# Two conditioned transformer layers on eight cores: another order at the ends and openings of the attentions, and another split of the PSUM banks between the two kinds of scores

### Which function is being tuned?

```python
def layer(x, c, ...):                      # x (8, 512, 288), c (8, 288)
    sh1, sc1, g1, sh2, sc2, g2 = split(silu(c) @ W_ada + b_ada, 6)
    h = norm(x) * (1 + sc1) + sh1          # layer 1: norm has a weight and a bias
    q, k, v = heads(h @ W_qkv + b_qkv, 16) # 16 heads of 18 channels
    p = softmax(q @ k.T * 18 ** -0.5)      # (512, 512) for each head
    x = x + g1 * ((p @ v) @ W_proj + b_proj)
    h = norm(x) * (1 + sc2) + sh2
    return x + g2 * (gelu(h @ W_fc1 + b_fc1) @ W_fc2 + b_fc2)   # width 1152

x = layer0(x, cond)    # gelu by tanh
x = layer1(x, cond)    # exact gelu
```

### What does the change do?

In the ends of the attentions, the fourth fc1 unit, its output and two gelu blocks move into the last slots; the last two fc1 units are taken out of PSUM through gelu and not as a copy; the last attention output is copied by VectorE and not by ScalarE; the first fc2 products come before the output projection, and fc2 of the two token tiles is interleaved. In the openings, the second "qk" unit comes ahead of the transposes of the second half, and projections, values and selections around slot 0 trade places. The maxima of the first group are transposed one slot earlier. An exponential whose result is thrown away is added before the second attention, two more selections go from VectorE to ScalarE, and the small layer-norm products of layer 1 go to GpSimd. The ring of "s1" and "mx" has two banks and not three, that of "s2" three and not two.

```diff
--- before.py
+++ after.py
@@ -66,7 +66,7 @@
 ADA_PARTS = (((0, 1), (2, 3, 4, 5)), ((0, 1), (2, 3), (4, 5)))
 
 
-SEL_BY_ACT = ((1, 0, 1, 0, 1, 1, 0, 1), (1, 0, 1, 0, 1, 1, 0, 1))
+SEL_BY_ACT = ((1, 0, 1, 0, 1, 1, 0, 1), (1, 0, 1, 1, 1, 1, 1, 1))
 
 
 def pair_heads(unit, tile, lp):
@@ -124,7 +124,7 @@
 
 def heads_steps(layer):
 
-    steps = [("qk", layer, 0, 2), ("tr", 0, layer, 1), ("qk_out", layer, 0, 2), ("qk", layer, 0, 0), ("mod", 0, layer, 1)]
+    steps = [("qk", layer, 0, 2), ("qk", layer, 0, 0), ("tr", 0, layer, 1), ("qk_out", layer, 0, 2), ("mod", 0, layer, 1)]
     steps += sel_steps(layer, 0, 2) + [("qk_out", layer, 0, 0), ("split", 0, layer, 1), ("qk", layer, 0, 1)]
     steps += sel_steps(layer, 0, 0) + [("qk_out", layer, 0, 1), ("v", layer, 0), ("v_out", layer, 0)]
     steps += [("qk", layer, 1, 2)] + sel_steps(layer, 0, 1) + [("qk_out", layer, 1, 2), ("v", layer, 1), ("v_out", layer, 1)]
@@ -133,9 +133,9 @@
 
 def first_half_rest(layer):
 
-    at = [(-10, ("qk", layer, 1, 1)), (-9, ("qk_out", layer, 1, 1)), (-7, ("sel", layer, 1, 4)),
-          (-4, ("v", layer, 2)), (-3, ("v_out", layer, 2)), (-2, ("v", layer, 3)), (-1, ("v_out", layer, 3)),
-          (1, ("qk", layer, 1, 0)), (2, ("qk_out", layer, 1, 0))]
+    at = [(-8, ("qk", layer, 1, 1)), (-5, ("v", layer, 2)), (-4, ("v_out", layer, 2)), (-4, ("qk_out", layer, 1, 1)),
+          (-3, ("v", layer, 3)), (-2, ("v_out", layer, 3)), (1, ("sel", layer, 1, 4)),
+          (3, ("qk", layer, 1, 0)), (4, ("qk_out", layer, 1, 0))]
     return at + [(PER_GROUP * g + PER_GROUP + 1, ("sel", layer, 1, e)) for g, e in enumerate((5, 6, 7, 3))]
 
 
@@ -147,6 +147,9 @@
           (13, ("tr", 1, layer, 0)), (14, ("mod", 1, layer, 0)), (16, ("split", 1, layer, 0))]
     for u in range(EARLY_FC1):
         at += [(18 + 2 * u, ("fc1", layer, 0, u)), (19 + 2 * u, ("fc1_out", layer, 0, u))]
+    end = NS - EARLY_AT
+    at += [(end, ("gelu", layer, c)) for c in range(2)]
+    at += [(end + 3, ("fc1", layer, 0, 3)), (end + 3, ("fc1_out", layer, 0, 3)), (end + 4, ("hsplit", layer, 0, 0))]
     return [(EARLY_AT + t, step) for t, step in at]
 
 
@@ -155,13 +158,11 @@
     def fc2(tt, *chunks):
         return [("fc2", layer, tt, c) for c in chunks]
 
-    steps = []
-    for u in range(EARLY_FC1, PAIRS):
-        steps += [("fc1", layer, 0, u), ("fc1_out", layer, 0, u)]
-    steps += [("tro", layer, 1), ("tro_hi", layer, 1), ("tro_lo", layer, 1), ("gelu", layer, 0)]
-    steps += [("proj", layer, 2), ("hsplit", layer, 0, 0), ("proj", layer, 3), ("hsplit", layer, 0, 1), ("x1", layer, 2),
-              ("stats", 1, layer, 2), ("x1", layer, 3), ("stats", 1, layer, 3), ("aggr", 1, layer, 1), ("hsplit", layer, 0, 2)]
-    steps += fc2(0, 0, 1, 2) + [("ln", 1, layer, 1)] + fc2(1, 0) + [("tr", 1, layer, 1)] + fc2(1, 1, 2)
+    steps = [("fc1", layer, 0, 4), ("fc1_out", layer, 0, 4)]
+    steps += [("tro", layer, 1), ("hsplit", layer, 0, 1), ("tro_hi", layer, 1), ("tro_lo", layer, 1)]
+    steps += fc2(0, 0) + [("proj", layer, 2), ("hsplit", layer, 0, 2), ("proj", layer, 3), ("x1", layer, 2)]
+    steps += [("stats", 1, layer, 2), ("x1", layer, 3), ("stats", 1, layer, 3), ("aggr", 1, layer, 1)]
+    steps += fc2(1, 0) + fc2(0, 1) + fc2(1, 1) + [("ln", 1, layer, 1), ("tr", 1, layer, 1)] + fc2(0, 2) + fc2(1, 2)
     steps += [("mod", 1, layer, 1), ("split", 1, layer, 1)]
     more = layer < LAYERS - 1
     steps.append(("x2", layer, 0))
@@ -177,7 +178,7 @@
         if u in (1, 2, 4):
             steps.append(("hsplit", layer, 1, u // 2))
     if more:
-        steps.append(("mod", 0, layer + 1, 0))
+        steps += [("exp_set",), ("mod", 0, layer + 1, 0)]
     steps += fc2(2, 0, 1, 2) + [("x2", layer, 2)]
     if more:
         steps += [("split", 0, layer + 1, 0), ("stats", 0, layer + 1, 2)]
@@ -197,7 +198,10 @@
         s = t + AHEAD
         if s < NS:
             at[t].append(("s1", layer, s))
-            if s % PER_GROUP == PER_GROUP - 1:
+
+            if s == PER_GROUP:
+                at[t] += [(kind, layer, 0) for kind in ("mx", "mx_hi", "mx_lo", "mx_out")]
+            elif s > PER_GROUP and s % PER_GROUP == PER_GROUP - 1:
                 for off, kind in zip((2, 2, 3, 3), ("mx", "mx_hi", "mx_lo", "mx_out")):
                     at[t + off].append((kind, layer, s // PER_GROUP))
     for n in range(BLOCKS):
@@ -230,7 +234,7 @@
     [(-14, ("ada_row", 0, 1)), (-13, ("ada_t", 0, 1)), (-12, ("ada_gate", 0, 2)), (-11, ("ada_gate", 0, 5)),
      (-11, ("b2_gate", 0)), (-10, ("ada_load", 1, 0)), (12, ("ada_row", 1, 0)), (13, ("ada_t", 1, 0)), (13, ("ada_load", 1, 1)),
      (20, ("ada_row", 1, 1)), (21, ("ada_gate", 1, 2)), (22, ("ada_t", 1, 1)), (21, ("ada_load", 1, 2)), (28, ("ada_row", 1, 2)),
-     (29, ("ada_gate", 1, 5)), (30, ("ada_t", 1, 2)), (31, ("b2_gate", 1))],
+     (29, ("ada_gate", 1, 5)), (30, ("ada_t", 1, 2)), (14, ("ada_ln", 0)), (31, ("ada_ln", 1)), (31, ("b2_gate", 1))],
     [])
 
 STEPS = schedule()
@@ -239,7 +243,7 @@
 
 
 NBANK = 8
-S1_BANKS, S2_BANKS, PV_BANK, LIN_BANKS = (0, 1, 2), (3, 4), 5, (6, 7)
+S1_BANKS, S2_BANKS, PV_BANK, LIN_BANKS = (0, 1), (2, 3, 4), 5, (6, 7)
 WIDE_BANKS = (6, 7, 0, 1, 2, 3, 4)
 BANK = {}
 
@@ -342,7 +346,7 @@
         ada_rows = hf[:, :, :].rearrange("p k n -> p (k n)")[:, 0:CREP]
         mod_a = sb("mod_a", (P, LAYERS, 2, 3))
         mod_b = sb("mod_b", (P, LAYERS, 2, 3))
-        mod_t = sb("mod_t", (P, 3))
+        mod_t = sb("mod_t", (P, 2, 3))
         ln_wb = sb("ln_wb", (P, 4, 3))
         gate = sb("gate", (P, LAYERS, 2, C))
         gate_b2 = sb("gate_b2", (P, LAYERS, C))
@@ -781,6 +785,10 @@
                 if kind == "ada_c":
                     act.wait_ge(cond_in, 32)
                     fn(csil[:, 1, :], csil[:, 0, :], ACT.Exp, scale=-1.0).then_inc(cond_exp, 1)
+                elif kind == "exp_set":
+
+                    act.wait_ge(cond_step, 3)
+                    fn(csil[:, 1, :], csil[:, 0, :], ACT.Exp, scale=-1.0)
                 elif kind == "ada_row":
                     layer, part = args
                     n = 32 * len(ADA_PARTS[layer][part])
@@ -878,7 +886,7 @@
                         else:
                             taken_out(act, "ada_row", 0, 1)
                     fn(probs[:, n % 2, t % GROUP, :], ps[:, :], ACT.Exp, scale=SCALE).then_inc(free, 1)
-                elif kind == "o_out":
+                elif kind == "o_out" and args[1] != 2 * GROUPS - 1:
                     layer, g = args
                     G = 2 * GROUPS * layer + g
                     ps, free = bank_filled(act, "pv", layer, g)
@@ -904,14 +912,13 @@
                             taken_out(act, "ada_row", 1, 2)
                     ps, free = bank_filled(act, "fc1", layer, h, u)
                     size = HALF * (min(2 * u + 2, FT) - 2 * u)
-                    fn(uf[:, TOK * u:TOK * u + size], ps[:, 0:size], gelu[layer] if h else ACT.Copy).then_inc(free, 1)
-                elif kind == "gelu" and args[1] == 0:
-                    layer, h = args
-                    for u in range(PAIRS):
-                        taken_out(act, "fc1", layer, h, u)
-                    for c in range(3):
-                        part = uf[:, 3 * HALF * c:3 * HALF * (c + 1)]
-                        fn(part, part, gelu[layer]).then_inc(gelu_done, 1)
+                    fn(uf[:, TOK * u:TOK * u + size], ps[:, 0:size], gelu[layer] if h or u >= EARLY_FC1 else ACT.Copy).then_inc(free, 1)
+                elif kind == "gelu":
+                    layer, c = args
+                    for u in range(3 * c // 2, (3 * c + 2) // 2 + 1):
+                        taken_out(act, "fc1", layer, 0, u)
+                    part = uf[:, 3 * HALF * c:3 * HALF * (c + 1)]
+                    fn(part, part, gelu[layer]).then_inc(gelu_done, 1)
 
         @block.vector
         def _(dve):
@@ -969,17 +976,6 @@
                         last = v.tensor_scalar(dst[0:3 * TAIL, layer, norm_of, 2:3], ps[0:3 * TAIL, 2 * P + 32 * j:2 * P + 32 * j + 1],
                                                float(which), None, ALU.add)
                     last.then_inc(free, 1)
-                    if layer == 1 and part != 1:
-
-                        norm_of = part // 2
-                        taken_out(dve, "ada_t", layer, part)
-                        dve.wait_ge(ln_in, 16 * 16)
-                        a, b = mod_a[:, layer, norm_of, :], mod_b[:, layer, norm_of, :]
-                        wait(dve, ada_step, 3 * norm_of)
-                        v.tensor_tensor(mod_t[:, :], a, ln_wb[:, 2 * norm_of + 1, :], ALU.mult).then_inc(ada_step, 1)
-                        dve.wait_ge(ada_step, 3 * norm_of + 1)
-                        v.tensor_tensor(b, b, mod_t[:, :], ALU.add).then_inc(ada_step, 1)
-                        v.tensor_tensor(a, a, ln_wb[:, 2 * norm_of, :], ALU.mult).then_inc(ada_step, 1)
                 elif kind == "w_split" and args == (0, W_QKV_TAIL):
                     split_tail(dve, v, *args)
                 elif kind == "stats":
```

(18 more changed lines are left out.)

### What did one profiled run look like?

The page is one execution under the profiler, slowest core; times in us unless marked ns, Lnnn a source line. Parts: engine busy times, 40 slices in busy tenths (PEclk is TensorE's granted clock), DMA queues, the critical chain, the costliest instruction groups (busy, mean ns, idle before and its releaser), DMA issues.

```text
span 321.7 us, 5584 instructions; the slowest of 8 cores (317.2 to 321.7 us)
## 1 busy us (share of the span) xinstructions
PE 267.2 (83%) x2003; PEld 205.7 (64%) x2003; DVE 192.0 (60%) x399; ACT 146.5 (46%) x287; POOL 106.5 (33%) x85
## 2 busy tenths in 40 slices
PE   0608989989799798796799977898999996978996
PEld 0208856865455575485789967685666664867896
DVE  6292654776855997401845646777888975118441
ACT  1212531366356565644314145257676756544130
POOL 5650006647872900200313000657991002003120
PEclk9999995799799999799899999999999999997999
DMA  6963002125542213000000000034200000000001
GB/s 141 282 135 87 3 1 82 28 91 124 144 138 49 55 39 88 3 2 1 0 2 0 2 0 1 2 93 109 97 3 2 3 4 1 2 0 0 19 20 39
DMA packets 11594, 15.20 MB, mean 47 GB/s; under 512 B 3168, under 2 KB 8772, under 8 KB 11568
## 3 DMA queue, kind: packets, MB, share of 16 engines
q1 hardware_dynamic: 11568, 14.85, 17.3%
HBM read 14.12 MB, written 0.59 MB: 46 GB/s over the span
## 4 chain that ended last, share of the span: by engine, by line
PE 51%; DVE 13%; issue 13%; POOL 11%; ACT 5%; DMA 4%; SPq 3%; POOLq 0%; DVEq 0%; ACTq 0%
PE ps L582 15%; PE ps L770 8%; PE ps L706 5%; PE ps L724 5%; PE ps L688 5%; POOL w_fc L1189 3%; DVE mx L1056 3%; PE ps L667 3%; PE ps L583 2%; POOL w_stage L1184 2%; PE ps L625 2%; DMA w_stage<-L_cond_b_qkv 2%; PE ps L668 2%; SPq L535 2%; DMA w_stage<-L_cond_fc_b 2%
## 5 line engine op out<-in xcount | busy, mean ns | idle before, releaser
L1056 DVE TENSOR_REDUCE mx<-ps 128x1 f32<-128x512 f32 x128 | 84.7, 685 | 31.7 <-PE ps L688 31.0
L880 ACT ACTIVATE probs<-ps 128x512 f32<-128x512 f32 x128 | 72.9, 590 | 46.4 <-PE ps L706 44.5
L706 PE MATMUL ps<-q_stack,k_stack 128*128 128x256 f32 x256 | 57.7, 311 | 3.8 <-ACT probs L880 3.2
L688 PE MATMUL ps<-k_stack,q_stack 128*128 128x512 f32 x128 | 53.9, 432 | 5.1 <-DVE mx L1056 3.7
L706 PEld LDWEIGHTS ps<-q_stack,k_stack 128*128 128x128 f32 x256 | 40.9, 192 | 19.4 <-ACT probs L880 9.1
L724 PE MATMUL ps<-probs,v_sb 128*32 128x256 f32 x512 | 36.0, 401 | 1.6 <-ACT probs L880 1.6
L770 PE MATMUL ps<-w_fc,hid 128*128 128x288 f32 x216 | 33.2, 313 | 2.2 <-DVE hid L1113 1.3
L770 PEld LDWEIGHTS ps<-w_fc,hid 128*128 128x128 f32 x216 | 31.4, 203 | 3.4 <-issue 1.4
L582 PE MATMUL ps<-hpost,w_fc 128*128 128x256 f32 x216 | 31.5, 287 | 1.6 <-DVE hpost L1024 1.6
L688 PEld LDWEIGHTS ps<-k_stack,q_stack 128*128 128x128 f32 x128 | 24.9, 196 | 10.9 <-DVE mx L1056 3.7
L582 PEld LDWEIGHTS ps<-hpost,w_fc 128*128 128x128 f32 x216 | 28.3, 191 | 3.7 <-DVE hpost L1024 2.1
(11 more groups left out here) (136 smaller groups left out, 424.8 us busy)
## 6 DMA issues: line engine op xcount, KB each, us to landing
w_stage<-L_cond_W_fc SPq DMA_DIRECT2D x4, 576.0 KB
w_stage<-L_cond_fc_w SPq DMA_DIRECT2D x4, 576.0 KB
uf<-L_cond_ada_w SPq DMA_DIRECT2D x3, 576.0 KB
probs<-L_cond_W_ada SPq DMA_DIRECT2D x2, 576.0 KB
q_stack<-hid SPq DMA_DIRECT2D x64, 2.0 KB
w_stage<-L_cond_W_qkv SPq DMA_DIRECT2D x2, 432.0 KB
residual<-x SPq DMA_DIRECT2D x2, 288.0 KB, 6.3
uf<-L_cond_W_ada SPq DMA_DIRECT2D x1, 576.0 KB
```

The source lines that it names most:

```text
L688: mm(ps[:, :], q_stack[:, i, p, q0:q0 + P], k_stack[:, p, :], start=True, stop=True).then_inc(done, 1)
L706: last = mm(ps[:, HALF * a:HALF * (a + 1)], k_stack[:, p, P * kt:P * (kt + 1)], q_stack[:, i, p, :], start=True, stop=True)
L880: fn(probs[:, n % 2, t % GROUP, :], ps[:, :], ACT.Exp, scale=SCALE).then_inc(free, 1)
L1056: v.tensor_reduce(mx[:, G % MX_RING, qt, 2 * pp + i:2 * pp + i + 1], ps[:, :], AX.X, ALU.max, negate=True).then_inc(free, 1)
```

### How fast was the old version?

| what | before |
|---|---|
| time, median of 3 (lowest to highest) | 321.92 us (321.84 to 324.41) |
| the profiled execution's own time | 323.57 us |
| span of its slowest core (range of all cores) | 321.7 us (317.2 to 321.7) |
| TensorE busy | 267.2 us, 83% |
| VectorE busy | 192.0 us, 60% |
| ScalarE busy | 146.5 us, 46% |
| GpSimd busy | 106.5 us, 33% |
| reductions of the maxima on VectorE | 128 of 685 ns, 84.7 us |
| exponentials on ScalarE | 128 of 590 ns, 72.9 us |

### Faster or slower?

New time over old: 1.005, so close to no change.

| | before | after |
|---|---|---|
| time, median | 323.58 us (9 runs) | 325.02 us (9 runs) |
| ratio, 95% interval | 1 | 1.005 (1.0027 to 1.0073) |
| span of the profiled slowest core | 321.7 us | 323.9 us |
| spans of all cores | 317.2 to 321.7 us | 321.4 to 323.9 us |

The kernel became about half a per cent slower. One of the nine executions of each kernel fell in a slower state (341.2 and 335.6 us), and the ratio is that of the others.

What follows compares the result with a forecast made beforehand. TensorE was taken as the bound, busy 267.2 of 321.7 us, with VectorE close behind in the attentions. Waits removed, 6.5 us, less 3 us lost, gave 3.5 us: 321.9 to 318.4 us, range 314.5 to 323.5 us.

Steps and rivals of the forecast that it cites:

- TensorE and VectorE bound the attentions together: Mid-attention, TensorE is the engine work queues for, busy 9.96 of 10 us; VectorE follows closely with 8.82 us.
- the smaller ring costs 3 us: In the attentions, two banks shared by maxima scores and transposed maxima leave VectorE one slot of slack: 3 us lost.
- The strongest way to the other side: In 16 groups, reduction and low part run in series, 0.6 us each, 10 us: 325.4 us; slower by over 1%: 0.18.
- the 3.7 us of waiting for reductions belonged to the ring of three: At the scores of the maxima, TensorE already waits 3.7 us with three banks; used beside the 3 us loss.
- the ends gain 3 us: Behind the attentions, fc2 products fill the projection's 3.5 us wait, gaining 2.5 us; waits for split hidden units lose 0.5 us.
- the openings gain 2 us: At the openings, first selections wait 5.5 us in eight waits for low parts; moving "qk" forward hides perhaps 2 us.
- a third bank for the transposed scores gains 1.5 us: At the transposed scores, a third bank takes 1.5 of the 3.2 us of waiting for the exponential.

### Why was the prediction wrong?

The forecast was 318.4 us, 3.5 us less than the 321.9 us of the kernel before: 6.5 us of waits taken out at the ends and openings, 3 us put in by the smaller ring. Measured beside each other, the changed kernel took 325.0 us and the kernel before 323.6 us.

The main cause of the measured outcome is the new dealing of the PSUM banks. The transposed maxima take a turn in the ring of the scores of the maxima, and that ring now has two banks. With everything else of the change kept and the old rings put back (three banks for the scores of the maxima, two for the transposed scores) the kernel took 310.9 us, 0.962 of the kernel before; with the rings as changed it took 325.0 us, 1.005 of it. The rings cost about 14 us, and the rest of the change gains about 12 us. Both sides were forecast too small, the loss by 11 us and the gain by 6 us.

- **That TensorE and VectorE bound the attentions together: right.** In a stretch of 10 us of the second attention they were busy 9.96 and 8.82 us before; in one after, 8.76 and 6.86 us. With fewer banks between them both stood idle, waiting for each other.
- **That the smaller ring costs 3 us: wrong, and this is the step that failed.** The 3 us stood beside three numbers, the 3.7 us of waiting for reductions before, the 1.38 us of a selection and the 0.40 us of the low part of the maxima on VectorE, but were not worked out from them. The cost is 14 us. What has to be counted is not how long VectorE works on the maxima but how long they hold a bank: 1.9 us from the transpose on TensorE over ScalarE's high part to VectorE's low part. In that time the ring of two has one bank left, so reduction, low part and next scores run one behind the other, and TensorE waited 9.1 us in ten places for the low part, against 1.1 us before. With a bank of their own for the transposed maxima, two for the scores and two for the transposed scores, the kernel took 313.5 us, and that wait was gone: 11 of the 14 us. With the maxima moved into the ring of the transposed scores it took 318.0 us, and those waited 8.0 us instead.
- **The strongest way to the other side, which was named: the right mechanism, but its time is luck.** It had reduction and low part run one behind the other, 0.6 us for each of 16 groups, 10 us in all, which gave 325.4 us, 3.5 us more than before. That is close to the 325.0 us measured only because two misses nearly cancel and the kernel before took 323.6 and not 321.9 us: the loss was 14 and not 10 us, the gain 12 and not 6.5 us. In the trace after, the ten waits were 0.9 us each. It was given a chance of 0.18, and the only ground to be found for that is the 3.7 us of waiting with three banks, which told little of two.
- **That the 3.7 us of waiting for reductions belonged to the ring of three: wrong.** These waits had another cause. Six instructions on 128 x 3 elements on VectorE, part of the layer norm of layer 1, were held up to 2.66 us while GpSimd ran instructions on up to 128 x 1152 elements. With those six on GpSimd and nothing else changed, the waits fell from between 2.8 and 4.2 us to 0.2 us on every core, and the kernel took 317.6 us, 0.983 of the kernel before. The forecast put this part of the change at nothing, and it brings 5.6 us. The Trainium skill, SBUF — State Buffer, "Who interferes with whom", says that VectorE's second input and GpSimd share one pair of ports under an exclusive lock, so that an instruction with two SBUF inputs waits for a whole GpSimd instruction that reads SBUF. The trace agrees: the product that began 0.13 us after GpSimd's ended with it, after 2.55 us, where one that did not have to wait took 0.16 us.
- **That the ends gain 3 us: right in kind, too small.** In the profile after, the wait of the projection fell from 3.5 to 1.1 us and that of fc2 from 1.3 us to none. The kernel with the ends and the six instructions changed, old rings kept, took 0.966 of the kernel before, against 0.983 with the six alone: about 5 us for the ends. The whole tail behind the second attention shrank from 39.3 to 36.4 us.
- **That the openings gain 2 us: near in size, but not where it was put.** The openings on top of the ends led from 0.966 to 0.962, about 1.5 us by ratios whose intervals overlap; in the traces the stretch between the attentions shrank from 55.6 to 52.7 us. The forecast took the gain from 5.5 us that the selections wait for a low part. The profile names no releaser for those 5.5 us ("issue"). After, 3.2 us of them were left, 1.4 us of waiting for a low part stood at the same selections and 2.2 us at projections, so these waits moved and did not shrink. What shrank between the attentions is the wait of transposes for VectorE's normalised rows, from 2.3 us with the ends and the six instructions alone to 0.7 us with the openings too, the same on every core.
- **That a third bank for the transposed scores gains 1.5 us: not seen as time.** With all of the change but the old rings, the waits for the exponential were 2.0 to 2.8 us on the eight cores; with the third bank they were 0.5 to 1.4 us. So the waits shrank about as forecast. The rings as a whole lost, and no run gave that ring a third bank without taking one from elsewhere.

How the end gained is to be seen in the timeline after, behind the second attention (start, us, engine, line; L774 is fc2, L586 the projection):

```profile
293.97 1.44 PE L774 MATMUL ps<-w_fc,hid 128*128 128x288 f32 x9
...
294.53 0.37 ACT L902 ACTIVATE hpost<-ps 96x256 fp32r<-96x256 f32 x1
294.74 0.69 DVE L1088 TENSOR_TENSOR hpost<-ps,hpost 128x512 fp32r<-128x512 f32 x1 [0.98 <-ACT hpost L900]
...
295.98 1.02 PE L586 MATMUL ps<-w_proj,hpost 128*128 128x288 f32 x6 [0.57 <-DVE hpost L1088]
```

and in that of the kernel before on core 1, where L582 is the projection:

```profile
286.01 1.03 PE L582 MATMUL ps<-w_proj,hpost 128*128 128x288 f32 x6 [1.76 <-DVE hpost L1087]
```

Nine fc2 products of 1.44 us together stand in the place of a wait of 1.76 us, of which 0.57 us is left.

### What carries over to other kernels?

When a ring of PSUM banks is made smaller, count for each tile in it how long it holds its bank, from the first matmul to the last reader, over all engines in between. Here a small tile with a long way through two engines cost 11 us in a ring of two, against a bank of its own; a ring of three that it shared was no slower than its own bank (310.9 against 313.5 us). And look in the trace for tiny instructions with long durations: the one that took sixteen times its free duration here was held up by another engine, and the engines behind it waited too. A change of many parts is best timed part by part, since here parts worth 12 us of gain and 14 us of loss all but cancelled.

### What did the runs show that had not been expected?

- A VectorE product or sum on 128 x 3 elements with both inputs in SBUF took between 0.15 and 2.66 us in the traces of the eight cores before, by whether GpSimd was in a product or cast of its own; on GpSimd it took 0.2 us.
- The new rings alone cost 19 us in the kernel before, but 14 us in the changed kernel. Two waits of TensorE are larger in the first: for reductions, 7.7 against 2.7 us, and for the low part of the maxima, 13.6 against 9.1 us. Of the first, 2.2 us on every core stand right behind three of the six layer-norm instructions, so these weigh on a ring of two as well. The second was 9.2 us when the openings were changed beside the rings, and that kernel was 2.4 us faster. How the 5 us divide is not shown: no run has the new rings with those six instructions alone moved.
- The traces show four table loads on ScalarE in every kernel, of 1.28 us each. The one for the second attention's exponentials stood directly ahead of the first of them before; after, it stands ahead of the discarded exponential, about 40 us earlier. No time is seen for it: at a granted clock of 1.00 the second attention took 79.9 us with the load inside it (the kernel before, and that with the ends and the six instructions changed) and 79.9 us without it (all changed but the rings). No run has this exponential alone.
